# Three row gathers in flight instead of two in a recommendation tower

**Profile.** The page is one execution under the profiler, slowest core; times in us unless marked ns, Lnnn a source line. Parts: engine busy times, 40 slices in busy tenths (PEclk is TensorE's granted clock), DMA queues, the critical chain, the costliest instruction groups (busy, mean ns, idle before and its releaser), DMA issues.

```text
span 269.0 us, 4409 instructions
## 1 busy us (share of the span) xinstructions
PE 193.9 (72%) x1646; PEld 121.9 (45%) x1659; DVE 145.7 (54%) x384; ACT 81.2 (30%) x144; POOL 117.8 (44%) x124
## 2 busy tenths in 40 slices
PE   0677860688953845799983136959967999898995
PEld 0442410115740234465771024635744685576783
DVE  1132623985537457568940325958842799574440
ACT  0354681573003803006320002202420231353332
POOL 6234333777235263543411256647575236642000
PEclk9995975557995557979996558995995799999999
DMA  7989995112994926295899811341111781100000
GB/s 268 386 264 298 398 406 226 20 22 45 389 336 129 343 63 202 73 299 218 268 372 283 208 27 20 105 171 20 27 21 22 210 280 22 23 16 15 2 0 0
DMA packets 13557, 43.70 MB, mean 162 GB/s; under 512 B 3216, under 2 KB 4256, under 8 KB 13408
## 3 DMA queue, kind: packets, MB, share of 16 engines
q1 hardware_dynamic: 9392, 39.42, 41.7%
q0 software_dynamic: 3712, 3.81, 6.7%
q10 hardware_dynamic: 432, 0.19, 0.3%
HBM read 43.14 MB, written 0.27 MB: 161 GB/s over the span
## 4 chain that ended last, share of the span: by engine, by line
DMA 57%; PE 12%; issue 11%; POOL 10%; another core or an unknown queue 4%; DVE 4%; ACT 1%; POOLq 0%; DVEq 0%
DMA rows<-tab,idc 56%; POOL rows L451 7%; POOL rows L466 4%; PE ph L1256 3%; PE ph L1257 3%; PE ph L1260 3%; DMA idc<-ids_cols 1%; DVE z L646 1%; PE ph L1280 1%; PE ph L1276 1%; PE ph L1277 1%; ACT h L971 1%; DVE hots L564 1%; DVE picked L591 0%
## 5 line engine op out<-in xcount | busy, mean ns | idle before, releaser
L451 POOL DMA_INDIRECT rows<-tab,idc x68 | 69.3, 1019 | 74.6 <-DMA rows<-tab,idc 61.8
L466 POOL DMA_INDIRECT rows<-tab,idc x48 | 46.0, 959 | 51.6 <-DMA rows<-tab,idc 41.7
L1256 PE MATMUL ph<-z_hi,w_hi 126*128 126x512 f32 (+1 forms) x96 | 46.9, 488 | 4.6 <-DVE z L646 2.2
L1260 PE MATMUL ph<-z_lo,w_hi 126*128 126x512 f32 (+1 forms) x96 | 42.2, 440 | 7.4 <-DVE z_lo L652 7.4
L1257 PE MATMUL ph<-z_hi,w_lo 126*128 126x512 f32 (+1 forms) x96 | 41.4, 432 | 0.0
L1260 PEld LDWEIGHTS ph<-z_lo,w_hi 126*128 126x128 f32 (+1 forms) x96 | 20.4, 212 | 13.6 <-DVE z_lo L652 8.6
L1256 PEld LDWEIGHTS ph<-z_hi,w_hi 126*128 126x128 f32 (+1 forms) x96 | 20.4, 213 | 12.3 <-issue 6.0
L617 DVE TENSOR_REDUCE bsum<-rows 128x3 f32<-128x192 f32 x16 | 5.6, 352 | 36.4 <-DMA rows<-tab,idc 36.4
L564 DVE TENSOR_SCALAR hots<-hots,fc 125x2048 bf16<-125x2048 bf16 x28 | 20.8, 755 | 7.3 <-ACT hots L906 7.3
L611 DVE TENSOR_REDUCE asum<-rows 128x3 f32<-128x192 f32 (+2 forms) x16 | 6.8, 433 | 31.3 <-DMA rows<-tab,idc 31.3
L591 DVE SCALAR_TENSOR_TENSOR picked<-slot_b,fc,g 128x512 bf16<-128x512 bf16 x28 | 20.3, 741 | 5.3 <-PE g L1170 5.3
(11 more groups left out here) (88 smaller groups left out, 264.7 us busy)
## 6 DMA issues: line engine op xcount, KB each, us to landing
stage<-middle SPq DMA_DIRECT2D x17, 800.0 KB
hots<-shelf_scratch SPq DMA_DIRECT2D x17, 512.0 KB, 9.7
stage<-early SPq DMA_DIRECT2D x3, 768.0 KB
stage<-middle SPq DMA_DIRECT2D x3, 750.0 KB
stage<-early SPq DMA_DIRECT2D x3, 640.0 KB
rows<-tab,idc POOLq DMA_INDIRECT x116
slot_b<-slot_scratch SPq DMA_DIRECT2D x8, 224.0 KB, 12.2
stage<-early SPq DMA_DIRECT2D x3, 512.0 KB
```

What stands on the lines that cost most here:

```text
L451: pool.indirect_dma_start(rows[:, slot, i, :], None, gathered[i], bass.IndirectOffsetOnAxis(ap=idc[:, n, i:i + 1], axis=0)).then_inc(rows_ ...
L466: pool.indirect_dma_start(rows[:, slot, i, :], None, gathered[i], bass.IndirectOffsetOnAxis(ap=idc[:, n, i:i + 1], axis=0)).then_inc(rows_ ...
L1256: pe.matmul(ph[m][:, :], hi, z_hi[0:n, zi, :], start=(k == 0), stop=False)
L1260: mm = pe.matmul(ph[m][:, :], hi, z_lo[0:n, zi, :], start=False, stop=(k == KCH - 1))
```

**Old kernel.**

- timed runs: 271.08, 270.53, 271.18 us
- span of the profiled execution, first to last instruction: 269.0 us
- what the median of the runs has beside that span: 2.1 us
- TensorE busy: 193.9 us (72%)
- VectorE busy: 145.7 us (54%)
- GpSimd busy: 117.8 us (44%)
- ScalarE busy: 81.2 us (30%)
- moved by DMA: 43.70 MB, of it 3.81 MB by gathers
- mean granted TensorE clock: 0.816 of full speed

**Computes.**

```python
e = jnp.stack([tbl_0[ids[:, 0]], ..., tbl_38[ids[:, 38]]], axis=1)
s = jnp.sum(e, axis=-1)
z = s[:, _ROW] * s[:, _COL]                    # 39 * 38 / 2 products
h = jnp.concatenate([z, dense_ctx], axis=1)    # 757 columns
h = jnp.maximum(h @ W_top1 + b_top1, 0.0)      # 512
h = jnp.maximum(h @ W_top2 + b_top2, 0.0)      # 256
y = h @ W_top3
```

**Change tried.** A count runs over all 116 gathers, across tiles, kinds and chunks (`gather_index`). Gather `at` signals semaphore `at % 3`, and waits on the same one until gather `at - 3` has landed. The 32 semaphores become three. A row sum waits on all three, for the last gather of its tile and the two issued before it. The order of the gathers, the other waits of `fetch_a` and `fetch_b`, and every other engine's order are as before.

```diff
+IN_FLIGHT = 3
...
-        rows_a_in = [[sem(f"rows_a_in{t}_{x}") for x in range(2)] for t in range(ROW_RING)]
-        rows_b_in = [[sem(f"rows_b_in{t}_{x}") for x in range(2)] for t in range(ROW_RING)]
+        rows_in = [sem(f"rows_in{x}") for x in range(IN_FLIGHT)]
...
+        def gather_index(c, t, i):
+            before = sum(TILES * (NL - SUMMED[x]) for x in range(c))
+            if i < NA:
+                return before + t * (NA - SUMMED[c]) + i - SUMMED[c]
+            return before + TILES * (NA - SUMMED[c]) + t * NB + i - NA
...
+            def fetch(c, t, i):
+                n, at = c * TILES + t, gather_index(c, t, i)
+                if at >= IN_FLIGHT:
+                    pool.wait_ge(rows_in[at % IN_FLIGHT], 16 * (at // IN_FLIGHT))
+                pool.indirect_dma_start(rows[:, n % ROW_RING, i, :], None, gathered[i],
+                                        bass.IndirectOffsetOnAxis(ap=idc[:, n, i:i + 1], axis=0)
+                                        ).then_inc(rows_in[at % IN_FLIGHT], 16)
...
-                for j in range(NA - SUMMED[c]):
-                    i = SUMMED[c] + j
-                    if j >= 2:
-                        pool.wait_ge(rows_a_in[slot][j % 2], rows_a(c - 2, j % 2) + 16 * (j // 2))
-                    elif n:
-                        group_ahead_landed(c, t, "a", j)
...
+                for i in range(SUMMED[c], NA):
+                    fetch(c, t, i)
...
+            def rows_landed(c, t, i):
+                at = gather_index(c, t, i)
+                for x in range(at - IN_FLIGHT + 1, at + 1):
+                    dve.wait_ge(rows_in[x % IN_FLIGHT], 16 * (x // IN_FLIGHT + 1))
...
-                for x in range(2):
-                    dve.wait_ge(rows_a_in[slot][x], rows_a(c, x))
+                rows_landed(c, t, NA - 1)
```

More of the change, by code:

```diff
@@ L421, in _ @@
         def _(pool):
[L422 to L436, removed]
+            def fetch(c, t, i):
[5 more added lines that the diff above has]
+                                        ).then_inc(rows_in[at % IN_FLIGHT], 16)
             def fetch_a(c, t):
-                n = c * TILES + t
-                slot = n % ROW_RING
                 if c == 1 and t == 0:
@@ L443, in fetch_a @@
                 if c >= 2:
-                    pool.wait_ge(a_summed, n - ROW_RING + 1)
-                for j in range(NA - SUMMED[c]):
-                    i = SUMMED[c] + j
-                    if j >= 2:
-                        pool.wait_ge(rows_a_in[slot][j % 2], rows_a(c - 2, j % 2) + 16 * (j // 2))
-                    elif n:
-                        group_ahead_landed(c, t, "a", j)
-                    pool.indirect_dma_start(rows[:, slot, i, :], None, gathered[i],
-                                            bass.IndirectOffsetOnAxis(ap=idc[:, n, i:i + 1], axis=0)
-                                            ).then_inc(rows_a_in[slot][j % 2], 16)
+                    pool.wait_ge(a_summed, c * TILES + t - ROW_RING + 1)
+                for i in range(SUMMED[c], NA):
+                    fetch(c, t, i)
             def fetch_b(c, t):
-                n = c * TILES + t
-                slot = n % ROW_RING
                 if c >= 2:
[L459 to L468, removed]
+                    pool.wait_ge(b_summed, c * TILES + t - ROW_RING + 1)
+                for i in range(NA, NL):
+                    fetch(c, t, i)
             pool.memset(tparts[:, :, :], 0.0)
@@ L614, in sum_b @@
                 slot = (c * TILES + t) % ROW_RING
-                for x in range(2):
-                    dve.wait_ge(rows_b_in[slot][x], rows_b(c, x))
+                rows_landed(c, t, NL - 1)
                 dve.tensor_reduce(bsum[:, t, 0:NB], rows[:, slot, NA:, :], AX.X, ALU.add).then_inc(b_summed, 1)
```

**Outcome.** New time over old: 0.8654, so faster.

The changed kernel takes 235.32 us (median of 4 runs, 232.86 to 237.78), the kernel before 270.8 (4 runs, 268.69 to 271.18): a ratio of 0.8654 with a 95% interval of 0.8572 to 0.8736. The ratio is formed of the fast runs, those within 1.5% of the fastest run of their kernel, so it is not quite the quotient of the two medians, and the execution of 237.78 us is not in it. The forecast was 234.5.

What follows compares the result with a forecast made beforehand. It took waits for row gathers' DMA, 56% of the chain, as the bound. Terms 9.5 + 10.5 + 11 + 3.4 + 2 = 36.4 us off 269.0 gave 232.6 of span, plus 2.1 for the median: 234.5 us said, range 222 to 252.

Steps and rivals of the forecast that it cites:

- A pair spends one latency, so the pace is in flight over latency: Gathers beside loads: the second of a pair lands at most 1.2 us after the first; three fit in the same 6.2 us.
- Turns: Rival, 265 us, chance 0.07: DMA engines serve gathers one per turn between loads, so a third only waits longer.
- A third semaphore costs a sum nothing: At each row sum: three semaphores to wait for in place of two, costed at 0, bound 9.6 us over 32 sums.
- First chunk, middle fields: Sums of tiles 0 and 1: waits of 5.22 and 9.32 us go, giving VectorE a lead of 9.5 us.
- First chunk, large fields: Twelve gathers from 64.78 to 95.62: four threes replace six pairs, 10.5 us more, lead 20.
- Second chunk: Up to its large fields: TensorE becomes the bound, so 0 us gained of a 3.64 us wait, bounds 0 and 3.6.
- Lead stops: Rival, 251 us, chance 0.14: TensorE and ScalarE, busy 91% from 104.5 to 137, never use more than a lead of 20.
- Broadcast loads: Seven loads issued at 129.91: 11 of VectorE's 17.3 us of waits go, lead 31, bounds 0 and 21.
- Third chunk and end: Third and last chunk: 3.4 us at the sum at 177.99, and 2 us at the end, bounds 0 and 3.2.
- VectorE's wait for rows falls to some 15 us: Sign that the forecast is right: VectorE's total falls from 67.7 to some 15 us, most of it in the broadcast loads.
- All of it: Rival, 225 us, chance 0.15: gathers run so far ahead that even the broadcast loads find them done, lead 41 after them.
- slower: Rival, 274 us, chance 0.04: the third gather takes DMA time from table loads, 2.6 us, and the pace does not improve.

**Why the forecast came out, step by step.**

**A pair spends one latency, so the pace is in flight over latency: held.** One, two, three in flight take 6.2 (at 20.46), 6.4 (at 31.61) and 6.6 us (at 26.77) for a gather beside loads, and the kernels with 1, 2, 3, 4, 6 and 10 out take 434, 274, 235, 214, 199 and 196 us. *Turns* (265) is out by that, and by the latencies with up to ten in flight. The Trainium skill, DMA: Bandwidth & Descriptors, "Queues, rings and completion order", has each DMA engine drain one packet of a queue and then turn to the next. Had each gather paid a turn of its own, as this rival reads that rule, the first of three would have landed near 9 us beside table loads; the rows have 5.4 to 6.6.

**A third semaphore costs a sum nothing: held as far as rows go.** The kernels with two and with three in flight both have 4422 instructions; the fourth wait adds one to each of the 32 sums (4454), and six in flight (4486, two more per sum) are faster all the same.

**First chunk, middle fields: the sum held (10.2 for 9.5), its parts not.** The step let the wait of 9.32 us at tile 1 go whole and gave VectorE a lead of 0.3 at most when it comes there. It came at 34.22 - 2.77 = 31.45 for 35.57, a lead of 4.1, and 2.77 us of the wait were left. The stall ahead of ScalarE's copies, on which the 0.3 rested, is not in the profile after. TensorE, busy 0.25 of the 9 us from 39 to 48 before, is busy 6.95 of them after; that sign came true. How the gathers go out there is in GpSimd's timeline of the changed kernel, against the earlier trace rows:

```profile
33.65 0.94 POOL L426 DMA_INDIRECT rows<-tab,idc  x1 [1.90 <-DMA rows<-tab,idc]
34.90 0.94 POOL L426 DMA_INDIRECT rows<-tab,idc  x1 [0.31 <-issue]
36.84 0.94 POOL L426 DMA_INDIRECT rows<-tab,idc  x1 [1.00 <-DMA rows<-tab,idc]
39.28 1.44 POOL L426 DMA_INDIRECT rows<-tab,idc  x1 [1.49 <-DMA rows<-tab,idc]
```

Beside the loads most do not go out three at a time, 1.25 us apart and then a pause, as the prediction had it; each waits for the landing of the one three back. The period of three, 5.6 us (33.65 to 39.28), is as forecast.

**First chunk, large fields: missed** (4.1 for 10.5). The step took a third of 30.5 us, 10 us, from the count alone, six pairs to four threes. From the issue of the first of these gathers to the last sum they took 26.8 us for 30.8, and 24.8 and 26.1 with no lead ahead of them: a fifth less at most. Why a fifth and not a third isn't settled by these runs. A reading: six of the eleven issues behind the first follow at 1.25 us, GpSimd's own pace, and a third gather in flight can't shorten that.

**Second chunk: missed, on the other side** (6.1 for 0, above the bound of 3.6). TensorE, busy 29.60 of 32.50 us, was taken as the bound, with its work at a fixed length. The windows of this step, from the sum at 95.62 to those at 131.54 before, and from 81.33 to 111.13 after, with those of the last stretch behind them:

```profile
95.62:131.54 35.92, 27.62 (x221) 18.69 (x224) 25.89 (x48) 9.31 (x16) 16.78 (x18) 0.82 0.55 178
...
177.99:246.06 68.07, 59.33 (x383) 41.00 (x385) 47.59 (x156) 18.63 (x32) 36.98 (x38) 0.87 0.26 67
```

```profile
81.33:111.13 29.80, 23.78 (x225) 16.40 (x224) 25.95 (x48) 9.42 (x16) 17.43 (x18) 0.94 0.65 217
...
149.92:211.11 61.19, 53.77 (x377) 37.90 (x376) 47.33 (x156) 18.16 (x31) 37.41 (x37) 0.94 0.30 85
```

VectorE's work in them is the same (48 and 156 instructions), and so, nearly, are TensorE's weight loads (224 and 224, 385 and 376); TensorE is busy 3.8 and 5.6 us less at a granted clock of 0.94 and 0.94 for 0.82 and 0.87. VectorE's waits for rows behind the sum at 95.62 fell from 6.7 to 3.5 us as well, and that was kept: 3.2 of the 6.1. The rest are small waits that are gone after, 1.9 us of them with no named releaser, 1.1 for TensorE and ScalarE. *Lead stops* (251) is out: the lead grew through the stretch that was to swallow it.

**Broadcast loads: missed in size** (6.2 for 11). The seven loads came 20.4 us earlier, as forecast (109.49 against 129.91). Gathers there have the latencies of before (7.29, 6.76 and 8.91 us against 8.11 and 6.32), and threes do pass twelve of them in 28 us where pairs passed eight: the 57th to the 68th go out from 106.09 to 130.48, and the next at 134.25. But the first sum of the third chunk needs the 71st, by the prediction's own count of eight and seven behind them, and twelve of those fifteen do not bring it to the end of the stretch. Its issue, before and then after:

```profile
163.82 0.95 POOL L451 DMA_INDIRECT rows<-tab,idc  x1 [0.33 <-issue]
```

```profile
136.75 1.39 POOL L426 DMA_INDIRECT rows<-tab,idc  x1 [0.30 <-DMA rows<-tab,idc]
```

So that sum came at 139.67, not near 135, and these 4.7 us are nearly all that the step has too much. VectorE stands there for rows meanwhile: 4.22, 6.88, 3.64 and 1.32 us, up to and with that sum.

**Third chunk and end: missed low in sum** (1.5 + 4.9 for 3.4 + 2). The step looked at waits for rows only and found them few past 182. VectorE's timeline of before has two others there:

```profile
202.50 0.32 DVE L601 SCALAR_TENSOR_TENSOR mid_picked<-bc,mid_slot,g 128x100 f32<-128x100 bf16 x1 [4.70 <-remote]
...
207.77 0.32 DVE L601 SCALAR_TENSOR_TENSOR mid_picked<-bc,mid_slot,g 128x100 f32<-128x100 bf16 x1 [3.99 <-remote]
```

"remote" stands where the profile has no releaser. These products read what TensorE made, and the page of before counts 1646 matmuls where that of after has 1659, so it is most likely a late TensorE whose record is missing; that is argued, not shown. After, the same products wait 1.1 us in all, and a new wait of 6.69 for rows stands at 179.98. This is also the rest of VectorE's account: of the idle time that went, 21.0 us were waits for rows, 10.6 "remote" (8.7 of them here), and 1.4 what the other waits sum up to. Not all of it reached the end: at VectorE's last sum the lead was 35.0 (246.06 to 211.11), and 1.9 of it went in what follows.

**"VectorE's wait for rows falls to some 15 us": missed**, 46.7 are left. *All of it* (225) is out by these waits, *slower* (274) by the time: its own condition, that the waits of the sums shrink by no more than 2.6 us, did not hold, and the shelves' loads landed 10.0 us after their issue for 9.7 before (medians).

So the direction and the rough size came out because the mechanism was right. That the number came out to within 1 us is luck: terms wrong by 2 to 6 us each, three too large and two too small, cancelled but for 3.4 us, and the profiled execution from which they are read lies 2.5 us above the median.

**What to carry to other kernels.**

Where the chain lies in small gathers, divide a gather's latency beside the loads by the time in which its engine can issue the next one: that many (here 5.2 to 7.6 us by 1.25, so four to six) belong in flight. Here each step up to six that was run, from one to two, three, four and six, gained, and ten gained nothing more. Follow the lead of one waiting instruction from stretch to stretch rather than summing waits: here the broadcast loads came 20 us earlier together with VectorE, so a lead of 20 us did not get it past them. For each sum count the gathers up to the last one that it needs. Read every wait of the engine that sets the pace, those without a named releaser too.

**What the runs showed of the hardware.**

A gather's latency beside loads hardly grows with the gathers out: in one stretch with the DMA engines busy 96 to 99% its median is 5.2 us with one in flight, 5.8 with two and 6.2 with about five (ten allowed), and with six a gather still goes out each 1.25 us.

TensorE's busy time for the same 1659 products was not fixed. The page's slices of before and then of after (busy tenths, granted clock in tenths; 5 is the lower level, 1.2 GHz, 9 is the upper, 2.4 GHz):

```profile
PE   0677860688953845799983136959967999898995
...
PEclk9995975557995557979996558995995799999999
```

```profile
PE   0497975769907767799960659799962999999994
...
PEclk9999996559975679999996599999997699999999
```

Eleven slices at the lower level became four. Counted from 0, most of them stand at or behind slices in which TensorE was half idle or more: 6 to 8, 12 to 14, 22 and 23 before, 12 and 22 after. From one to six in flight the mean granted clock goes 0.703, 0.844 (the new semaphores at two), 0.889, 0.928, 0.966, and TensorE's busy time from 216.1 to 171.6 us. So a wait that goes seems to pay a second time there; no run changed the clock alone, so this stays a reading of where the slices stand.
